# A vision block with four experts: another gate, one region of rows per expert, and a tile loop in which GpSimd only moves data

**Profiler page.** The page is one execution under the profiler, slowest core; times in us unless marked ns, Lnnn a source line. Parts: engine busy times, 40 slices in busy tenths (PEclk is TensorE's granted clock), DMA queues, the critical chain, the costliest instruction groups (busy, mean ns, idle before and its releaser), DMA issues.

```text
span 1607.0 us, 48057 instructions
## 1 busy us (share of the span) xinstructions
PE 1399.0 (87%) x14109; PEld 1302.8 (81%) x14110; DVE 1120.1 (70%) x2115; ACT 850.9 (53%) x1583; POOL 758.6 (47%) x888
## 2 busy tenths in 40 slices
PE   5899999999969996537549888888999999999997
PEld 5899999999969996425438877777889899898987
DVE  3687777777775566897747665655677777777775
ACT  4575555555533331637536555555556566565664
POOL 1111222222225541327768888888655555455454
PEclk9999999999989998556769999999999999999999
DMA  8557464464314444002242222222211111111121
GB/s 278 216 204 293 141 228 179 140 228 180 137 42 131 131 129 143 3 13 78 79 148 87 90 88 90 87 90 83 74 59 52 56 56 57 57 52 59 48 64 32
DMA packets 80265, 176.81 MB, mean 110 GB/s; under 512 B 11994, under 2 KB 61080, under 8 KB 79582
## 3 DMA queue, kind: packets, MB, share of 16 engines
q1 hardware_dynamic: 55218, 124.38, 23.5%
q0 software_dynamic: 20224, 40.72, 7.2%
q10 hardware_dynamic: 4780, 11.20, 2.1%
HBM read 130.06 MB, written 47.47 MB: 110 GB/s over the span
## 4 chain that ended last, share of the span: by engine, by line
PE 28%; POOL 11%; issue 10%; DMA 5%; DVE 4%; ACT 1%; POOLq 1%; DVEq 1%; ACTq 0%
PE cps L1106 14%; PE cps L1121 12%; POOL rows L756 7%; DMA out<-H 5%; POOL out L1192 2%; DVE bn L807 2%; POOL H L1183 1%; PE cps L1096 1%; PE cps L1097 1%; DVEq L807 1%; POOL H L1182 0%; DVE hTl L863 0%; ACT H L1010 0%; DVE H L954 0%; POOLq L745 0%
## 5 line engine op out<-in xcount | busy, mean ns | idle before, releaser
L1106 PE MATMUL cps<-H,w1s 128*128 128x256 f16 x3150 | 450.0, 274 | 9.1 <-ACT H L1024 4.7
L1121 PE MATMUL cps<-w2s,H 128*128 x3780 | 418.8, 247 | 41.2 <-DVE H L945 30.6
L1024 ACT ACTIVATE H<-cps,b1s 128x256 f32<-128x256 f32 x630 | 297.9, 473 | 274.0 <-PE cps L1106 246.2
L1121 PEld LDWEIGHTS cps<-w2s,H 128*128 128x128 f16 x3780 | 325.5, 98 | 75.0 <-issue 58.1
L1106 PEld LDWEIGHTS cps<-H,w1s 128*128 x3150 | 300.0, 98 | 40.0 <-issue 14.9
L274 PE MATMUL acc<-wp,xh 128*128 128x192 f16 x1176 | 291.5, 248 | 9.9 <-DVE xl L356 9.8
L276 PE MATMUL acc<-wp,xh 128*128 128x192 f16 x1176 | 291.0, 247 | 0.0
L277 PE MATMUL acc<-wp,xl 128*128 128x192 f16 x1176 | 291.0, 247 | 0.0
L1192 POOL DMA_INDIRECT out<-H x210 | 224.8, 1070 | 140.0 <-issue 139.4
L952 DVE CAST H<-H 128x512 f16<-128x512 f32 x315 | 146.7, 466 | 160.1 <-ACT H L1024 155.2
L424 POOL COPY H<-xr 128x384 f32<-128x384 f32 x168 | 85.5, 509 | 363.6 <-PE tp L261 348.1
(11 more groups left out here) (152 smaller groups left out, 2062.9 us busy)
## 6 DMA issues: line engine op xcount, KB each, us to landing
xr<-x SPq DMA_DIRECT2D x84, 896.0 KB, 4.6
H<-rows SPq DMA_DIRECT2D x105, 196.0 KB
skew<-kpad SPq DMA_DIRECT2D x48, 394.0 KB, 3.4
wsplit<-H ACTq DMA_DIRECT2D x1, 5376.0 KB, 14.9
out<-H POOLq DMA_INDIRECT x210
rows<-H,dest POOLq DMA_INDIRECT x197, 2.4
w1s<-wsplit SPq DMA_DIRECT2D x2, 1536.0 KB, 9.5
H<-w ACTq DMA_DIRECT2D x1, 2304.0 KB, 42.5
```

What stands on the lines that cost most here:

```text
L1024: act.activation(gel[:, b, :], ps[:, bank, 0:TS], ACT.Gelu, bias=b1s[:, bass.ds(NB * ex + b, 1)], scale=1 / WSCALE).then_inc(gel_done, 1)
L1106: mm = pe.matmul(o, w1s[:, h, bass.ds(ex * HID + part * W1F + b * P, P)], mov, start=(n == 0), stop=(n == 4))
L1121: mm = pe.matmul(o, g[:, s, b, t], w2s[:, h, bass.ds(ex * (NB * D) + b * D, D)], start=(b == 0 and j == 0 and n == 0), stop=(b == NB - 1 a ...
```

**Starting point.**

| what | value |
|---|---|
| time, median of 3 runs | 1610.1 us (1609.14 to 1610.15) |
| the profiled execution's own time | 1608.8 us |
| its span | 1607.0 us |
| TensorE busy, matmuls | 1399.0 us (87%) |
| VectorE busy | 1120.1 us (70%) |
| ScalarE busy | 850.9 us (53%) |
| GpSimd busy | 758.6 us (47%) |
| layer one / layer two matmuls | 3150, 450.0 us / 3780, 418.8 us |
| sorting transfers (L756) / output transfers (L1192) | 197, 199.5 us / 210, 224.8 us |

**Task.**

```python
gate_logits = jnp.einsum('bte,en->btn', x, Wg) + bg          # x: normalised tokens, 192 channels
top = jnp.argmax(gate_logits, axis=-1)                       # one of 4 experts
h = jax.nn.gelu(jnp.einsum('bte,neh->nbth', x, W1) + b1[:, None, None, :], approximate=False)   # 768 hidden
y = jnp.einsum('nbth,nhe->nbte', h, W2) + b2[:, None, None, :]
onehot = jax.nn.one_hot(top, N_EXP, dtype=x.dtype)
out = jnp.einsum('nbte,btn->bte', y, onehot)                 # h + out is the result
```

**Patch.** Gate: raw rows are turned (two fp32 transposes a token, channels 0 to 127 and 64 to 191) and multiplied by the gate's weights in fp32, with the mean of the weights' columns taken off; VectorE scales the logits by the row's factor afterwards. Waves are 80 and 117 columns. Every expert has its own region in DRAM, which both waves fill; only complete tiles are in the first list (36 are certain), the rest in the second, so there are 102 tiles in all, and a list of places says where each lies. In the tile loop VectorE adds residual and bias, ScalarE rounds the last pair of gelu blocks, GpSimd issues transfers alone, and the output transfers read the token numbers from the loaded tile itself.

```diff
-WAVES = (74, 123)
-WAVE_TILES = tuple((n * P + E * (TS - 1)) // TS for n in WAVES)
-NT = sum(WAVE_TILES)
+WAVES = (80, 117)
+NT = (L * P + E * (TS - 1)) // TS
+READY_TILES = ((WAVES[0] * P - E * (TS - 1)) // TS, NT)
+PADS = 2 * NT - L
+REGION = (NT + 1) * TS
...
 # SyncE: loads of tiles
-            def load(i, s):
-                wait(sp, xn_ready, i - 3)
-                wait(sp, z_done, i - 3)
-                sp.dma_start(xt[:, s, :, :].rearrange("p j c -> p (j c)"), x_rows(i)).then_inc(x_in[s], 16)
-            n0 = WAVE_TILES[0]
-            sp.wait_ge(sorted0, 16 * 2 * WAVE_TILES[0])
+            def load(i, s, w):
+                waits(sp, (ready[1], 1), (xn_ready, i - 3), (z_done, i - 3), (scattered[s], 8 * (i - s)))
+                sp.dma_start(xt[:, s, :, :].rearrange("p j c -> p (j c)"), x_rows(sp, i, w)).then_inc(x_in[s], 16)
+            n0 = READY_TILES[0]
+            sp.wait_ge(ready[1], 1)
+            sp.wait_ge(pad_ready, 3)
+            for h in range(2):
+                sp.dma_start(w2s[:, h, :], wsplit[:, h * WF + 2 * W1F:(h + 1) * WF]).then_inc(w2_in, 16)
+            sp.wait_ge(sorted0, 16 * WAVES[0])
...
+        def x_rows(sp, i, w):
+            place = sp.value_load(places[w][0:1, bass.ds(i, 1)]).with_bounds(min_val=0, max_val=E * REGION // TS - 1)
+            return rows[bass.ds(TS * place, TS), :].rearrange("(p j) c -> p (j c)", j=2)
...
 # VectorE: the tile loop
             def split_h(i, s, b):
-                dve.wait_ge(gel_done, NB * i + b + 2)
-                wait(dve, y_done, i - 1)
-                dve.tensor_copy(gh[:, s, b:b + 2, :], gel[:, b:b + 2, :]).then_inc(gh_done, 1)
-                dve.wait_ge(gh_done, NB // 2 * i + b // 2 + 1)
+                if b == NB - 2:
+                    dve.wait_ge(gh_act, i + 1)
+                else:
+                    dve.wait_ge(gel_done, NB * i + b + 2)
+                    wait(dve, y_done, i - 1)
+                    dve.tensor_copy(gh[:, s, b:b + 2, :], gel[:, b:b + 2, :]).then_inc(gh_done, 1)
+                    dve.wait_ge(gh_done, 2 * i + b // 2 + 1)
                 dve.tensor_tensor(gl[:, s, b:b + 2, :], gel[:, b:b + 2, :], gh[:, s, b:b + 2, :],
                                   ALU.subtract).then_inc(gs_done, 1)
+            def residual(i, x_slot, uses, w):
+                ex = expert_of(dve, i, w)
+                waits(dve, (ready[1], 1), (x_in[x_slot], 16 * uses),
+                      (scattered[x_slot], 8 * (i - x_slot)))
+                dve.tensor_tensor(z[:, x_slot, :, 0:D], xt[:, x_slot, :, 0:D], b2s[:, bass.ds(ex, 1), :].to_broadcast([P, 2, D]),
+                                  ALU.add).then_inc(z_done, 1)
...
             def tile(i, r, it, w, first=False, last=False):
                 split_h(i, r % 2, 0)
                 if not last:
                     split_x(i + 1, (r + 1) % 2)
                 split_h(i, r % 2, 2)
                 split_h(i, r % 2, 4)
                 if not first:
-                    output(i - 1, (r + 1) % 2)
+                    output(i - 1, (r - 1) % 4, (r + 1) % 2)
+                residual(i, r, it + 1, w)
...
 # ScalarE: the gate, and the end of a tile
+            def group(g, s, k):
+                act.wait_ge(g_turn, g + 1)
+                wait(act, g_logit, g - 1)
+                act.activation(hA[:, s, 0:k * P], turned_tokens(s, 0)[:, 0:k * P], ACT.Copy)
+                act.activation(hB[:, s, 0:k * P], turned_tokens(s, 1)[:, 0:k * P], ACT.Copy).then_inc(g_evac, 1)
...
                     if b == 4 and not (isinstance(i, int) and i + 2 >= NT):
                         norm_x(i + 2, (r + 2) % 4, r % 2, it + (r + 2) // 4 + 1)
+                high_h(i, r % 2, NB - 2)
+            def high_h(i, s, b):
+                act.wait_ge(gel_done, NB * i + b + 2)
+                wait(act, y_done, i - 1)
+                act.activation(gh[:, s, b:b + 2, :], gel[:, b:b + 2, :], ACT.Copy).then_inc(gh_act, 1)
...
 # TensorE: the gate
+            def turn(g, s, k=TG):
+                wait(pe, g_evac, g - 1)
+                for i in range(k):
+                    row = token_row(TG * g + i)
+                    pe.transpose(turned_tokens(s, 0)[:, i * P:(i + 1) * P], row[:, 0:P], ident[:, :])
+                    mm = pe.transpose(turned_tokens(s, 1)[:, i * P:(i + 1) * P], row[:, LOW:D], ident[:, :])
+                mm.then_inc(g_turn, 1)
+            def logits(g, s, k, w):
+                pe.wait_ge(g_evac, g + 1)
+                for i in range(k):
+                    o = gate_logits(w)[:, bass.ds(E * (TG * g - sum(WAVES[:w]) + i), E)]
+                    pe.matmul(o, hA[:, s, i * P:(i + 1) * P], wg[:, 0, :], start=True, stop=False, skip_group_check=True)
+                    mm = pe.matmul(o, hB[:, s, i * P:(i + 1) * P], wg[:, 1, :], start=False, stop=True,
+                                   skip_group_check=True)
+                mm.then_inc(g_logit, 1)
...
 # GpSimd: the tile loop
-            def residual(i, x_slot, s, uses):
-                ex = expert_of(pool, i)
-                waits(pool, (ready[1], 1), (x_in[x_slot], 16 * uses), (scattered[s], uses_scatter(i, s)))
-                bias = b2s[:, bass.ds(ex, 1), :].to_broadcast([P, 2, D])
-                pool.tensor_copy(zi[s], xt[:, x_slot, :, TOKEN].bitcast(I32)).then_inc(zi_done, 1)
-                pool.tensor_tensor(z[:, s, :, 0:D], xt[:, x_slot, :, 0:D], bias, ALU.add).then_inc(z_done, 1)
-            def store(i, s):
-                waits(pool, (ready[1], 1), (o_done, i + 1), (zi_done, i + 1))
-                for j in range(2):
-                    pool.indirect_dma_start(out=out_rows, out_offset=bass.IndirectOffsetOnAxis(ap=zi[s][:, j:j + 1], axis=0),
-                                            in_=z[:, s, j, 0:D], in_offset=None, bounds_check=B * L - 1,
-                                            oob_is_err=False).then_inc(scattered[s], 16)
+            def store(i, x_slot):
+                waits(pool, (ready[1], 1), (o_done, i + 1))
+                for j in range(2):
+                    place = xt[:, x_slot, j, TOKEN:TOKEN + 1].bitcast(I32)
+                    pool.indirect_dma_start(out=out_rows, out_offset=bass.IndirectOffsetOnAxis(ap=place, axis=0),
+                                            in_=z[:, x_slot, j, 0:D], in_offset=None, bounds_check=B * L - 1,
+                                            oob_is_err=False).then_inc(scattered[x_slot], 16)
...
-            for i in range(WAVE_TILES[0]):
-                tile(i, i % 4, i // 4, first=i == 0)
+            for i in range(READY_TILES[0]):
+                if i:
+                    store(i - 1, (i - 1) % 4)
                 send(pool, 1, sent(i), sent(i + 1))
```

More of the change, by code:

```diff
@@ L595, in _, with group_tokens @@
                     turn(g + 2, s % 2)
[L598 to L611, removed]
-        for j in range(2):
-            group(2 * it + g0 + j, (g0 + j) % 2, TG, TG)
-    for g in range(g0 + 2 + 2 * pairs, g1):
-        group(g, g % 2, tokens(g), tokens(g + 1))
+NG = (L + TG - 1) // TG
+ROOT_AT = (14, 40)
+def group_tokens(g):
+    return max(0, min(TG, L - TG * g))
 def tile_loop(eng, tile):
     for i in range(4):
-        tile(i, i, 0, first=i == 0)
-    with eng.Fori(1, NT // 4 - 1) as it:
+        tile(i, i, 0, 0, first=i == 0)
+    with eng.Fori(1, READY_TILES[0] // 4) as it:
         for r in range(4):
-            tile(4 * it + r, r, it)
+            tile(4 * it + r, r, it, 0)
+    with eng.Fori(READY_TILES[0] // 4, NT // 4 - 1) as it:
+        for r in range(4):
+            tile(4 * it + r, r, it, 1)
     for i in range(4 * (NT // 4 - 1), NT):
-        tile(i, i % 4, i // 4, last=i == NT - 1)
+        tile(i, i % 4, i // 4, 1, last=i == NT - 1)
 def waits(eng, constant, *counts):
@@ L655, in stage_c @@
         dest = [sb(st, f"dest{w}", [P, n], I32) for w, n in enumerate(WAVES)]
-        paddest = [sb(st, f"paddest{w}", [P, 8], I32) for w in range(2)]
+        paddest = sb(st, "paddest", [P, 8], I32)
         padrow = sb(st, "padrow", [P, ROW])
-        experts = sb(st, "experts", [1, NT], I32)
+        experts = [sb(st, f"experts{w}", [1, NT], I32) for w in range(2)]
+        places = [sb(st, f"places{w}", [1, NT], I32) for w in range(2)]
         gate_stack = ExitStack()
@@ L690, in stage_c @@
         mx = sb(gs, "mx", [P, NW])
-        cnt = sb(gs, "cnt", [P, 8 * E])
+        (tot, count, tiles, tiles_before, fresh, upto, first_at, shift, jump, region, region_tiles, base, gap, gaps, pad_at,
+         pad_jump) = (sb(gs, name, [P, E]) for name in (
+             "tot", "count", "tiles", "tiles_before", "fresh", "upto", "first_at", "shift", "jump", "region",
+             "region_tiles", "base", "gap", "gaps", "pad_at", "pad_jump"))
         gate_stack.close()
@@ L725, in stage_c @@
+        dest_done = [sem(f"dest_done{w}") for w in range(2)]
         ready = [sem(f"dest_ready{w}") for w in range(2)]
+        pad_ready = sem("pad_ready")
+        gh_act = sem("gh_act")
```

(167 more changed lines are left out.)

205 lines of the change are left out of this document (78 added, 127 removed).

**Predicted.** The prediction took the tile loop, closed over one tile by loads waiting for stores, to bound the kernel: 837 us start + 102 tiles * 11.2 + 36 sending + 8 tail = 2023, stated as 2020 us, range 1900 to 2100.

**Outcome.** The edit cost 27.6% of the run time.

| what | before | after |
|---|---|---|
| time, median | 1609.9 us (1609.14 to 1610.15, 4 runs) | 2052.8 us (2052.09 to 2054.39, 4 runs) |
| ratio after / before, 95% interval | | 1.2755, 1.2735 to 1.2776 |
| the profiled execution's own time, its span | 1608.8 us, 1607.0 us | 2053.4 us, 2051.5 us |
| first tile's rows land and ScalarE begins on them | 822.1 us | 923.5 us |
| from there to the end of the span | 784.9 us | 1128.0 us |

The two stretches add up to the whole difference of the spans, 444.5 us: 101.4 us lie before the first tile, 343.1 us in the tile loop. There is less work in the loop (102 tiles for 105), and every engine but TensorE is less busy; the time has gone into waits.

What follows compares the result with a forecast made beforehand.

Steps and rivals of the forecast that it cites:

- The main cause: Tile loop: a load waits until the store of the tile four earlier has landed; 11.2 us a tile, before 6.94.
- a ring within one tile: Tile loop: output, store, load, normalising, gelu, rounding, low half and next output wait in turn; 10.4 us before semaphores and address.
- The length of a lap: Tile loop: time of one tile round the closed loop, 11.2 us including semaphores and the load's address.
- store and landing: Tile loop: from the end of an output to the landing of its store, 4.73 us.
- semaphores and address: Tile loop: semaphores and the looked-up address of the load, estimated at 0.8 us a tile.
- The additional microsecond a tile while GpSimd sends wave two: Tile loop: about 1 us more a tile for 36 tiles while GpSimd still sends, 36 us in the sum.
- the tail: End of the kernel: 8 us added to the sum after the tiles.
- The start of the tile loop: End of the gate: first tile about 15 us later than 822, at 837, from VectorE's steps and second-layer weight loads.
- the total: Whole kernel: 837 + 102 * 11.2 + 36 + 8 = 2023, stated as 2020 us; slower had chance 0.90.
- The strongest way to the other side: Tile loop: loads land ahead of the last gelu, TensorE holds 6.94 us a tile, about 1560 us; faster had chance 0.08.
- TensorE idle for 40% of the loop: Tile loop: TensorE idles 40% and its clock may fall now and then, which the range holds.

**Why the prediction was right, and where its terms were not.**

The main cause is the one that was forecast: a tile's load waits until the output rows of the tile four earlier have landed, because the output transfers read their token numbers from the slot that the load overwrites. The load's rows are normalised on ScalarE ahead of the last gelu of a tile, and that gelu's low half comes ahead of the output on VectorE, so each output waits for the landing of the output before it. The trace has 10.86 us from output to output in the lap that was read, 11.0 on average late in the loop, in place of TensorE's 6.94, and SyncE's queue waited 975.7 us for output transfers. With the token numbers copied aside in 0.16 us, and nothing else taken back, the kernel fell from 2052.8 to 1664.6 us: the wait is worth 388 of the 443 us lost. That this is a ring within one tile, not just a long way, showed when VectorE's output was put ahead of that low half: with the same wait the kernel took 1740.0 us. The other 101 us of loss, less 47 us that the rest of the change won in the loop, are a gate that ends later; there the forecast had the wrong size.

Point by point:

- The length of a lap, forecast 11.2 us, was 11.0 on average late in the loop. The parts of the lap of 10.86 us: from the end of an output (1709.96 us) to the start of the normalising that its store released (1717.50), 7.54 us, forecast 4.73 for store and landing, 2.38 for the load and 0.8 for semaphores and address, 7.91 together; from there to the end of the next output, 3.32, forecast 3.28 from the rows for normalising, gelu, rounding, low half and output. Durations read from the kernel before held; only the 0.8 was about twice too much.
- The additional microsecond a tile while GpSimd sends wave two was mis-sized: the outputs came 11.16 us apart on average while it sent and 11.01 after, so it was about 0.15 us. GpSimd sends while the ring is elsewhere. With these terms (102 laps of 11.2 us, 36 us for the sending, 8 us for the tail) the tile loop was put at 1186 us, and it took 1128.0.
- The start of the tile loop was the term that failed: forecast 15 us later than before, it came 101.4 us later. The forecast named the right work (fp32 turns and logits make TensorE work more per group) but added nothing for it: its 15 us were an estimate for VectorE's longer list and the weights loaded ahead, and it had no row for an fp32 matmul that loads 128 by 128 weights for four columns. Such a matmul took 0.41 us (eight in the 3.28 us from 691.39 to 694.67), about 161 us for 394 of them, at a granted clock of 0.50. With the gate's turned rows and weights in fp16, and nothing else changed, the first rows landed at 793.4 us instead of 923.5 and the kernel took 1924.9 us.
- So the total, 2020 forecast and 2052.8 measured, is as close as it is by luck, two errors that partly cancel: 86 us too little at the start, 58 us too much in the loop. The mechanism of the loop is not luck; every link of the ring was named and stands in the trace.
- The strongest way to the other side that the forecast named, loads landing ahead of the last gelu with TensorE at 6.94 us a tile, is what the kernel with copied token numbers does (6.98 us a tile), yet it ends at 1664.6 us, not at the 1560 us that was given: that sum held the same 15 us for the gate, and the start, at 925.0 us instead of 837, is 88 of the 105 us between them.
- The forecast had TensorE idle for 40% of the loop, with its clock falling now and then. It was idle for about a quarter (70 to 77 us busy in each 100 us from 1000 to 2000 us), at a granted clock of 0.88 to 0.95, and it does not bound the loop.

What the change meant to win in the tile loop is there once the wait is gone: 738.3 us against 784.9 in the kernel before, of which three tiles of 6.94 us explain 21. The rest lies where GpSimd still sends wave two: there the outputs of the kernel before came 7.96 us apart on average (the first 40), and those of the kernel with copied token numbers 7.33 (the first 36, with one wait of 11 us for the last rows of wave two); late in the loop it is 6.97 and 6.98. That GpSimd has less to do there fits this, but no run separated it.

**What to carry to other kernels.**

Before a copy is dropped because its source is still in memory, ask who will overwrite that source: reading the slot in place turns a short use into one that lasts until a transfer has landed, and the next load inherits the wait. Then follow that wait through the in-order lists of the engines once round; if it comes back to itself within one tile, the sum of that way is the time of a tile, whatever each engine's busy share is. A matmul's cost is to be taken from a row of its own data type and shape: four columns in fp32 cost 0.41 us here.

**What the runs showed of the hardware.**

A store by indirect transfer took 2.3 us from issue to landing for 128 rows of 768 bytes, and a load of 196 KB 2.4 us. The Trainium skill ("DMA: Bandwidth & Descriptors", section "Anatomy of one DMA — SWDGE (gpsimd) path") gives a nearly fixed 2.0 us a transfer, most of it until the write is confirmed, plus the bytes over 436 GB/s; that makes 2.2 us for such a store, an estimate, and the trace agrees. By that, smaller stores would hardly have shortened the ring; no run tried it.

The granted clock of TensorE stayed at 0.50 (1.2 GHz) in every window read of the gate from 640 to 900 us, although the records show the engine busy in 60.00 of 60 us (640 to 700); with the logits in fp16, busy 50.87 of 60 us, it was 0.86. The Trainium skill ("TensorE: Matmul & The Clock Gate", section "What's actually happening") says that activity releases the throttle; in this gate a full busy column did not, so that column alone does not tell what clock will be granted. These two kernels came into the gate alike: at 1.00 from 620 to 628 us, at the end of the convolution, then with nothing on TensorE from 632 to 636 us, and at 0.50 from 636 to 640. With fp16 logits the clock was back at 1.00 from 648 to 656 us; with fp32 logits it was 0.50 up to 900. The turns are the same instructions in both, so the rounding of the logits to fp16 made the difference, by their data type or by the turns that then follow more closely; which of the two was not tried. Nor are fp16 logits enough: the gate of the kernel before has them, and ran at 0.54, busy 34.10 of 44 us (656 to 700 us).

Turning a group at the start of the gate, right behind the convolution, the transposes came 0.11 us apart (from 628.65 us on; granted clock 0.92 from 628 to 632), and 0.21 us apart at 690 us (0.50): the same instructions at either level of the clock.
